# Block diagonal weights in the delta stage, gate statistics of three streams taken during it, FIR taps on three engines, spectral folding in 36 pieces

### What does this kernel compute?

```python
# q, k, v = silu(causal conv of hs @ Wq, Wk, Wv); 4 heads of 32; beta = sigmoid(hs @ Wb)
# _delta_chunkwise: 16 chunks of 32 tokens; q, k normalised; v, kb = v * beta, k * beta
A = where(tri_lo_strict, kb @ k.T, 0)
inv = solve_triangular(eye + A, eye)          # in each chunk and head
u, w = inv @ v, inv @ kb
for each chunk:                               # S: 32 x 32 state of a head
    attn = where(tri_lo, q_i @ k_i.T, 0)
    u_i = u_i - w_i @ S
    o = q_i @ S + attn @ u_i
    S = S + k_i.T @ u_i
local_short, local_long = fir(v, 5 taps), fir(v, 64 taps)
stats = mean, var, mean|x|, norm of each of (local_short, local_long, delta_out, v), by head
probs = softmax((gelu([hs, stats] @ mlp_w1 + b1) @ mlp_w2 + b2) / temp) * (1 - 2 * .08) + floor
o = probs . (local_short, local_long, delta_out, v) + sigmoid(conv_res_logit) * local_short
out = rmsnorm(o) @ Wo
```

### What does the change do?

- The products axr, wu and kwu and the z of levels 2 and 3 take one matmul per chunk, whose weights are a 128x128 block diagonal over the four heads. ScalarE writes those blocks into slots that GpSimd zeroed. The identity of a level is put into the PSUM bank by a bf16 matmul ahead of z, so that the mask is one VectorE operation. The product of level 1 and the transposes of k are laid out anew.
- ScalarE copies y out while VectorE transposes it.
- Of the 64 taps, 14 go to VectorE, 10 to ScalarE (product) and GpSimd (sum), and 40 stay on TensorE, as 10 groups, 3 of them in the inputs stage. The 5 short taps move to the inputs stage. v is projected ahead of q and k.
- Mean, squares and magnitudes of the short, long and v streams, and the W1x products, are done on TensorE within the delta stage, among wu, kwu and the chain. The gate stage adds the delta stream alone, with its activation tables loaded ahead.
- The folding of the spectral weights is 36 operations of 512 columns, in eight places of the gate and feed-forward stages; its third row of 2048 is scaled by ScalarE as before.
- Of the spectral weights 2 taps of 5 are loaded at the start, 3 after the shifted copies of v; the other late weights after the delta stage.

The diff, cut:

```diff
 def l0_inputs(nc, m, d):
+        load_taps(sp, m, d, FW_FIRST, TAPS)
+        sp.wait_ge(m.marks["delta"], 1)
+        load_later(sp, m, d)
...
+        yield 24
+        long_taps(nc, pe, m, GROUPS_BETWEEN["inputs"], m.marks["taps_done"])
...
+        for k in range(FIR_S):     # vector: the 5 short taps
...
+        near_taps(nc, v, m, V_BETWEEN["inputs"])
...
-        nc.vector.transpose(m.s(KT), m.s(KN))
-        nc.vector.transpose(m.s(KBT), m.s(KB))
+V_BETWEEN = {"inputs": 5, "level": (1, 1, 1), "xr": 4, "wu": 2}
+G_BETWEEN = {"gram": 2, "copied": (4, 2, 0), "xr": 0, "wu": 2}
+GROUPS_BETWEEN = {"inputs": 3, "xr": 2, "axr": 2, "wu": 3}
-GROUPS_BETWEEN = {"z": (0, 1, 2), "y": (0, 1, 2), "xr": 2, "axr": 2, "wu": 3, "kwu": 3}
 def l0_delta(nc, m):
+        def by_blocks(bank, blocks, rhs, g):
+            for n in chunks(g):
+                last = nc.tensor.matmul(halves(bank)[:, :, cols(n % GRP)], blocks[:, n, :, :], rhs[:, :, cols(n)], start=True, stop=True)
+            return last
...
-            paired(AXR_PS[g], NAT, XR, g).then_inc(S["axr"], 1)
+            by_blocks(AXR_PS[g], nat_blocks, XR, g).then_inc(S["axr"], 1)
...
+        pe.wait_ge(S["abs_sq"], 4)
+        for s, first in ((0, True), (3, False)):
+            for what in ("mean", "sq"):
+                stream_stat(nc, m, what, s, start=first)
...
-            paired(WU_PS[g], XTST, R, g).then_inc(S["wu"], 1)
+            by_blocks(WU_PS[g], xt_blocks, R, g).then_inc(S["wu"], 1)
...
+            if n <= 12:            # within the chain
+                hidden(nc, m, (n - 1) // 4, 128 * ((n - 1) % 4), 128 * ((n - 1) % 4) + 128)
+            if n in FL_STATS_AT:
+                pe.wait_ge(S["abs_sq"], 6)
...
-                link(nc.vector.tensor_tensor(ch(m.s(WST)[:, gc]), ch(m.ps[Z_PS[g]][:, gc]), gmask(f"level{s}"), ALU.mult))
-                nc.vector.tensor_tensor(ch(m.s(ZST)[:, gc]), ch(m.s(WST)[:, gc]), gmask("ident_st"), ALU.add).then_inc(S["z_plus"], 1)
+                nc.vector.tensor_tensor(ch(m.s(ZST)[:, gc]), ch(m.ps[Z_PS[g]][:, gc]), gmask(f"level{s}"), ALU.mult).then_inc(S["z_plus"], 1)
 def l0_gate(nc, m):
-        for s in range(4):
-            nc.tensor.matmul(m.ps[0][0:16, :], sel[:, 16 * s:16 * s + 16], streams[s], start=(s == 0), stop=(s == 3))
...
-        for h in range(4):
-            nc.tensor.matmul(m.ps[3 + h][:, :], m.W("W1x"), m.h, start=True, stop=False)
+        stream_stat(nc, m, "mean", D_STREAM, stop=True).then_inc(S["mean"], 1)
+        pe.wait_ge(S["squared"], 1)
+        stream_stat(nc, m, "sq", D_STREAM, stop=True).then_inc(S["sq_sum"], 1)
+        pe.wait_ge(S["abs"], 1)
+        stream_stat(nc, m, "abs", D_STREAM, stop=True).then_inc(S["abs_sum"], 1)
 def fold_weights(nc, m, d):
+    GATE, FFN = 142, 195
+    ROOM = ((GATE + 1, 3), (GATE + 14, 9), (GATE + 32, 4), (GATE + 46, 4), (GATE + 48, 2), (FFN + 0.5, 3), (FFN + 6, 5), (FFN + 8.5, 6))
```

More of the change, by code:

```diff
@@ L36 @@
 LAG = 14
-STAGE_SEMS = 34
+STAGE_SEMS = 38
 GELU_TANH = "gelu_and_others"
+SQRT = "sqrt_and_others"
 LN_EXP = "natural_log_exp_and_others"
@@ L350, in load_all, with load_taps, load_later @@
     sp.dma_start(two(BASIS_AT)[:, 0:768], d["basis"]).then_inc(n["basis"], 16)
-    sp.dma_start(m.fw, d["fw"].rearrange("p (t k n) -> p t k n", t=TAPS, k=4)).then_inc(n["taps_fft"], 16)
+    load_taps(sp, m, d, 0, FW_FIRST)
+FW_FIRST = 2
+def load_taps(sp, m, d, first, end):
+    src = d["fw"].rearrange("p (t k n) -> p t k n", t=TAPS, k=4)
+    sp.dma_start(m.fw[:, first:end, :, :], src[:, first:end, :, :]).then_inc(m.loads["taps_fft"], 16)
+def load_later(sp, m, d):
+    n = m.loads
     sp.dma_start(m.w[:, W_FIRST:], d["w"][:, W_FIRST:]).then_inc(n["w_rest"], 16)
@@ L466, in raw_taps, with tap_input, long_taps, near_taps @@
     return m.work[:, TAP_W, 0:4 * FIR_L].rearrange("p (q k) -> p q k", q=4)
+def tap_input(m, n, k):
+    vp = m.work[:, VS:VS + 2, :].rearrange("p a n -> p (a n)")
+    return vp[:, 64 - (n - 1) + k:64 - (n - 1) + k + L]
+def long_taps(nc, pe, m, k, done):
+    if k and not m.fir_groups:
+        pe.wait_ge(m.marks["tap_weights"], 4)
+        pe.wait_ge(m.loads["shifted"], 16 * 4 * SHIFTS)
+    for j in range(m.fir_groups, m.fir_groups + k):
+        back = SHIFTS * (FIR_L // SHIFTS - 1 - j)
+        for q in range(4):
+            last = nc.tensor.matmul(m.ps[FIR_PS][32 * q:32 * q + 32, :], stacked_taps(m)[:, q, j, :], shifted_values(m)[:, q, REACH - back:REACH - back + L],
+                                    start=(j == 0), stop=(j == FIR_GROUPS - 1))
+    m.fir_groups += k
+    if k and m.fir_groups == FIR_GROUPS:
+        last.then_inc(done, 1)
+def near_taps(nc, v, m, k):
+    for j in range(m.v_taps, m.v_taps + k):
+        tap, acc = FIR_L - 1 - j, m.s(V_SUM)
+        w = m.W("fir_l")[:, tap:tap + 1]
+        if j == 0:
+            nc.vector.tensor_scalar(acc, tap_input(m, FIR_L, tap), w, None, ALU.mult).then_inc(m.marks["near_taps"], 1)
+        else:
+            v.wait_ge(m.marks["near_taps"], j)
+            nc.vector.scalar_tensor_tensor(acc, tap_input(m, FIR_L, tap), w, acc, ALU.mult, ALU.add).then_inc(m.marks["near_taps"], 1)
+    m.v_taps += k
+def by_head_blocks(m, slot):
+    return m.work[:, slot:slot + 4, :].rearrange("p a n -> p (a n)").rearrange("p (c q t) -> p c q t", q=H, t=32)
+def streams_of(m):
+    vs = m.work[:, VS:VS + 2, :].rearrange("p a n -> p (a n)")[:, 64:64 + L]
+    return m.s(SHORT), m.s(FL), m.s(DELTA), vs
+def stream_stat(nc, m, what, s, first=0, end=L, start=False, stop=False):
+    bank, row, src = {"mean": (MEAN_PS, 0, streams_of(m)[s]), "sq": (SQ_PS, 32, m.s(STREAM_SQ[s])), "abs": (ABS_PS, 64, m.s(STREAM_ABS[s]))}[what]
+    return nc.tensor.matmul(m.ps[bank][row:row + 16, first:end], m.T("stat_sel")[:, 16 * s:16 * s + 16], src[:, first:end], start=start, stop=stop)
+def hidden(nc, m, h, first=0, end=L):
+    return nc.tensor.matmul(m.ps[HID_PS[h]][:, first:end], m.W("W1x"), m.h[:, first:end], start=(first == 0), stop=False)
 def st_over_chunks(mask):
@@ L514, in tensor @@
             nc.tensor.matmul(m.ps[1 + i][:, :], m.T("head_ones"), m.s(slot), start=True, stop=True).then_inc(S["norms"], 1)
+            if i == 0:
+                pe.wait_ge(m.loads["w_first"], 16)
+                nc.tensor.matmul(m.ps[0][:, :], m.W("Wb"), m.h, start=True, stop=True).then_inc(S["qkv"], 1)
+        yield 24
+        long_taps(nc, pe, m, GROUPS_BETWEEN["inputs"], m.marks["taps_done"])
     def scalar(a, S):
@@ L554, in vector @@
                 v.wait_ge(m.loads["taps"], 16)
-                for p in range(3):
+                for p in (2, 0, 1):
                     nc.vector.tensor_tensor(m.qkvw[:, p, :, :], prep_of(m)[:, 128 * p:128 * p + 128].unsqueeze(1).to_broadcast([128, 4, 128]),
                                             m.work[:, TAPS_AT + p, :].rearrange("p (j n) -> p j n", j=4), ALU.mult).then_inc(S["qkvw"], 1)
+        yield 16
+        v.wait_ge(m.marks["values"], 1)
+        v.wait_ge(m.loads["w_first"], 16)
+        for k in range(FIR_S):
+            if k == 0:
+                tap = nc.vector.tensor_scalar(m.s(SHORT), tap_input(m, FIR_S, k), m.W("fir_s")[:, k:k + 1], None, ALU.mult)
+            else:
+                link(tap)
+                tap = nc.vector.scalar_tensor_tensor(m.s(SHORT), tap_input(m, FIR_S, k), m.W("fir_s")[:, k:k + 1], m.s(SHORT), ALU.mult, ALU.add)
+        near_taps(nc, v, m, V_BETWEEN["inputs"])
         yield 20
@@ L608, in l0_delta @@
     low, high = m.T("row_low")[:, 0:1], m.T("row_high")[:, 0:1]
-    FIR_PS = 6
-    tap_input = lambda n, k: vp[:, 64 - (n - 1) + k:64 - (n - 1) + k + L]
+    eye, eye_st = m.eye[:, 0:128], m.eye[:, 128:160].unsqueeze(1).to_broadcast([128, GRP, 32])
     def tensor(pe, S):
         yield 0
[L614 to L628, removed]
+        taps = lambda k: long_taps(nc, pe, m, k, m.marks["taps_done"])
         def by_head(out, slot, n, rhs):
@@ L704, in tensor @@
             last = by_head(m.ps[GS_PS][:, cols(n)], ZST, n, state(n))
-        last.then_inc(S["o"], 1)
+            if n == NCH - 1:
+                last.then_inc(S["o"], 1)
+            if n == GRP:
+                pe.wait_ge(S["au_sb"], 2)
+            if n <= 12:
+                hidden(nc, m, (n - 1) // 4, 128 * ((n - 1) % 4), 128 * ((n - 1) % 4) + 128)
+            if n in FL_STATS_AT:
+                pe.wait_ge(S["abs_sq"], 6)
+                part = FL_STATS_AT.index(n)
+                for what in ("mean", "sq", "abs"):
+                    stream_stat(nc, m, what, 1, 256 * part, 256 * part + 256)
+        hidden(nc, m, 3)
     def vector(v, S):
@@ L709, in vector @@
         link = linker(v, S["link"])
-        taps = [(m.s(SHORT), tap_input(FIR_S, k), m.W("fir_s")[:, k:k + 1], k == 0) for k in range(FIR_S)]
-        done = [0]
-        def fir_tap(k):
-            for acc, src, w, first in taps[done[0]:done[0] + k]:
-                if first:
-                    nc.vector.tensor_scalar(acc, src, w, None, ALU.mult).then_inc(S["fir_acc"], 1)
-                else:
```

(94 more changed lines are left out.)

291 lines of the change are left out of this document (176 added, 115 removed).

### Where does the old version spend its time?

One profiled execution on the slowest core, in us unless ns is written; L12 is line 12 of the kernel. 1 busy time (PEld: TensorE's weight loads), 2 busy tenths in 40 slices (PEclk: granted clock), 3 DMA queues, 4 the chain that ended last, 5 costly groups with the idle time before them and its releaser, 6 DMA issues. The chain is left out here.

```text
span 475.8 us, 7428 instructions; the slowest of 8 cores (460.5 to 475.8 us)
## 1 busy us (share of the span) xinstructions
PE 370.6 (78%) x2924; PEld 202.8 (43%) x2924; DVE 279.2 (59%) x504; ACT 193.8 (41%) x338; POOL 127.1 (27%) x130
## 2 busy tenths in 40 slices
PE   3945479869865648889999899975746796999794
PEld 0414244532521215466765247510123464767472
DVE  2049331248752139868898966799632444876573
ACT  2141001212802336656456544585245454544341
POOL 0500000000000000889987955786400000000000
PEclk9997598958955588988888788886755578999898
DMA  7999300000000000287330600000000000000000
GB/s 211 349 331 311 76 4 4 4 3 3 1 0 0 0 1 0 68 242 177 90 88 1 160 18 0 1 1 1 0 0 0 2 0 1 1 0 0 9 4 11
DMA packets 6631, 25.85 MB, mean 54 GB/s; under 512 B 2106, under 2 KB 2362, under 8 KB 6084
## 3 DMA queue, kind: packets, MB, share of 16 engines
q1 hardware_dynamic: 6596, 25.38, 18.6%
HBM read 20.27 MB, written 1.84 MB: 46 GB/s over the span
## 5 line engine op out<-in xcount | busy, mean ns | idle before, releaser
L1574 DVE TENSOR_TENSOR_SCAN work<-ps,work 128x512 f32<-128x512 f32 x64 | 77.9, 1218 | 17.4 <-issue 14.9
L1629 POOL TENSOR_TENSOR work<-work 128x512 f32<-128x512 f32 x63 | 79.5, 1271 | 25.0 <-DVE work L1574 22.8
L1453 PE MATMUL ps<-work 128*128 128x263 f32 (+1 forms) x204 | 57.1, 443 | 0.0
L1543 ACT ACTIVATE ps<-work,decay_rates 128x512 f32<-128x512 f32 x64 | 44.0, 690 | 18.2 <-DVE work L1574 15.2
L1453 PEld LDWEIGHTS ps<-work 128*128 128x128 f32 x204 | 45.0, 222 | 13.2 <-issue 3.7
L634 PE MATMUL ps<-work 32*32 32x32 f32 (+1 forms) x1768 | 30.5, 222 | 21.0 <-issue 9.1
L1562 DVE TENSOR_TENSOR work<-work,ps 128x512 f32<-128x512 f32 x64 | 42.4, 664 | 3.6 <-PE ps L1399 3.6
L1794 PE MATMUL ps<-work,weights 128*128 128x256 f32 x160 | 41.5, 405 | 2.4 <-DVE work L1836 2.1
L634 PEld LDWEIGHTS ps<-work 32*32 32x32 f32 x1768 | 26.3, 121 | 33.5 <-issue 21.7
L1794 PEld LDWEIGHTS ps<-work,weights 128*128 128x128 f32 x160 | 31.2, 201 | 10.9 <-issue 4.8
L1230 POOL MEMSET work<- 128x8 f32 x1 | 0.1, 107 | 127.7 <-DVEq L250 127.7
(11 more groups left out here) (333 smaller groups left out, 596.5 us busy)
## 6 DMA issues: line engine op xcount, KB each, us to landing
work<-scan_rows SPq DMA_DIRECT2D x48, 128.0 KB, 3.3
work<-in_fw_dram SPq DMA_DIRECT2D x1, 5120.0 KB, 26.4
weights<-in_w_dram SPq DMA_DIRECT2D x1, 3263.5 KB, 36.7
work<-work SPq DMA_DIRECT2D x16, 128.0 KB, 2.3
scan_rows<-work SPq DMA_DIRECT2D x3, 512.0 KB, 4.1
work<-work SPq DMA_DIRECT2D x16, 71.5 KB, 18.6
work<-in_time_dram SPq DMA_DIRECT2D x1, 1036.0 KB, 39.3
dft_chan_inv<-in_inv_dram SPq DMA_DIRECT2D x1, 1024.0 KB, 42.9
```

The costliest lines, as they stand in the source:

```text
L1453: last = nc.tensor.matmul(bank(unit)[:, 0:width[kind]], ps[j][0], ps[j][1], start=(j == 0), stop=(j == len(ps) - 1))
L1543: nc.scalar.activation(da_of(i)[:, :], m.s(pair_of(i)[0]), ACT.Exp, scale=m.a_rep[:, c:c + 1]).then_inc(S["da"], 1)
L1574: nc.vector.tensor_tensor_scan(h_of(i)[:, s], da_of(i)[:, s], dbu_of(i)[:, s], 0.0, ALU.mult, ALU.add).then_inc(S["h"], 1)
L1629: nc.gpsimd.tensor_tensor(hc(i), h_of(i), m.s(C_CREP + i // GROUP % 2), ALU.mult).then_inc(S["hc"], 1)
```

### How fast was the old version?

| | us |
|---|---|
| median of 3 runs | 476.65 (476.45 to 477.64) |
| profiled execution: its own time | 477.63 |
| profiled execution: span of its slowest core | 475.8 |
| inputs, to the first matmul of the delta stage | 0 to 35.1 |
| delta stage, to the first operation of the gate | 35.1 to 105.3 |
| gate stage, to the first matmul of the feed-forward's norm | 105.3 to 152.5 |
| all that follows | 152.5 to 475.8 |

### What was predicted before the run?

Stages were taken to run one after another, so savings on a stage's own chain (TensorE's in the gate) move the end. 476.65 less 16 (gate) and 5.5 (delta stage) gave 455 us, range 446 to 464.

### Did it help?

Faster: a run takes 5.1% less time than it did.

| | before | after |
|---|---|---|
| median, us | 476.65 (476.45 to 479.66, 5 runs) | 463.86 (452.32 to 466.51, 5 runs) |
| ratio of the times | | 0.9491 (0.9422 to 0.956) |
| profiled execution: own time, span | 477.63, 475.8 | 453.76, 452.0 |

The change made the kernel faster, but by less than the ratio says: in some executions of either kernel some cores are granted 0.77 of full clock instead of 0.87 from 209 us on, which costs 13.6 us; all runs of before in this table are of that kind, by their times, and neither of the two of after that the ratio takes is. Compared alike, 464.0 us (median of five runs of before, on another chip) stand against 453.0 (the two of after). From the first scan to the end, cores at the higher clock took 252.8 us before and 252.9 after.

A forecast was written before the change was run, and what follows sets the result against it.

The forecast's parts named there:

- The gate's 16 us: Gate stage: the first W1s product 14 us earlier, and 2 us given back by small fold pieces before the softmax.
- all 14 to the work moved ahead: Gate stage: only three delta-stream statistics products remain, so the first W1s product comes some 3.5 us in, 14 us earlier.
- The delta stage's 5.5 us: Delta stage: net gain of about 5.5 us after its gains and its costs.
- Fewer of the stops, perhaps 5: Delta stage: fewer stops within a run of small matmuls, one of them 4.2 us long; perhaps 5 us gained.
- Six tap groups off TensorE 5: Delta stage: six filter tap groups leave TensorE, a gain of 5 us.
- Block products, 5 on the path: Delta stage cost: 160 loads of 128x128 weights replace 640 small records, 18 us against 10, 5 ending on the path.
- The price of 113 ns per record: Delta stage: time assumed for each load of 128x128 weights in the block products, taken from the earlier profile.
- Early statistics and W1x pieces, 4 and 4: Delta stage costs: early statistics add 4 us; W1x pieces and statistics inside the chain of 0.64 us steps another 4.
- the copies' 18.6 us: Inputs stage: shifted copies took 18.6 us to land; the slower case had them hold TensorE for 10 us.
- Two transposes moved off its start 1.5: Delta stage: two transposes no longer stand at its start, a gain of 1.5 us.
- should fit VectorE's waits: Folding of spectral weights: its pieces were expected to fit VectorE's waits; no cost was put in the sum.
- 21.5 us forecast: Whole kernel: the gate's 16 us and the delta stage's 5.5 us, taken off 476.65 us.

### Why was the prediction right in its direction, and where its parts were wrong?

**What made the kernel faster** is the way in which the gate's statistics are summed and when. The sums for mean, squares and magnitudes now go to three different groups of PSUM rows, and TensorE runs sums of different groups at the same time; and three of the four streams are summed in the delta stage. From the delta stage's last add to the first W1s product, the gate's first matmul that needs the statistics, it took 18.5 us before and takes 5.1 now. With all statistics back in the gate it took 12.6. With all sums also in the same rows it took 18.0, in one execution; the same 24 records then took 11.81 us instead of 7.49 (one core each; 13.0 against 7.6 by the medians of eight). So, undone in this order, 7.5 us are the move and 5.4 the rows. At the first scan both together are worth 9.3 us of the 13.4 by which it moved, as the statistics cost the delta stage some 3 us; the medians of the times lie 12.8 apart. The other 4.1 are, by medians of the starts, the softmax 2.1 (0.3 of it one operation less, the rest the fold in small pieces), a delta stage that without the statistics ends 3.5 us sooner than before, and 1.6 at the gate's start (0.5 when counted core by core), less 3.0 that were given back behind the softmax. None of these was undone by itself.

The Trainium skill, page "TensorE: Matmul & The Clock Gate", section "Why this matters for your kernels", says that matmuls with few outputs run concurrently when each is put at another multiple of 32 PSUM partitions, and gives 2.38 times for three such. The runs here agree in kind and show 1.58 times on the two cores named (11.81 to 7.49 us; 1.7 by the medians) for sums of 16 rows, in an order in which the three aren't always side by side.

**The gate's 16 us** came: 14.0 from the last add of the delta stage to W1s and 2.1 from there to the softmax. But the prediction put all 14 to the work moved ahead, priced at the rows of before. The new row addresses in the call were not read, so that the size was right by luck, with some two fifths of its reason missing: moved with the sums already concurrent, the work is worth 7.5 us there, at a cost of 3.1 in the delta stage, and the rows are worth 5.4.

**The delta stage's 5.5 us did not come**: its end moved by 0.3. (From its first Gram product to its last add it is 1.5 us shorter, but it starts 1.0 us later.) The steps of that sum, one by one:

- "Fewer of the stops, perhaps 5": this failed. Stops over 0.8 us became fewer, two on each core where there were 2 to 7, but they sum to 5.9 us where it was 5.6. The first small products of level 1 stop for 2.2 to 5.7 us, and a second time for about 2. With the 3 MB load of spectral weights moved behind the filter, the first stop vanished and the stage ended 5.8 us earlier, 1.4 of them because it also began earlier. The change had kept that load at the start of the stage. The DMA trace points to late instructions: all 206 stops of this kind in the eight kernels' traces end 1.2 to 1.6 us after a 16 KB packet of the instruction queue has landed, and with the 3 MB in flight the stage's first such packet started 3.7 to 7.0 us after the first Gram product instead of 1.1 to 1.6.
- "Six tap groups off TensorE 5": the sum has no term for where the other ten groups stand, and that is its largest error. The wide groups between the levels held the clock up. Before, the half clock ended at 58 to 62 us; without them it lasts to 66 to 72 us, and from 45 to 65 us it is 0.50 on every core, with TensorE recorded busy for 17.9 to 20.0 of the 20 us and each 32-column record of block z (the block product of a level) at 215 ns. With the ten groups put back mostly among the levels, the clock there was 0.76 to 1.00, a block z took 3.76 us instead of 6.87, and the stage ended 7.2 us earlier though the same matmuls ran (2.3 of it ahead of the stage, which three groups no longer delay). The blocks did not bring the clock down: without any of them it was 0.50 to 0.53. What the six groups themselves gave was not tried.
- Block products, 5 on the path: right in size, by luck. The price of 113 ns per record holds at full clock (118 measured for 64 columns); z ran at 215. With all products by head again, the stage ended 5.0 us earlier (4.0 counted from its first product) and not more, because the small ones bring 7 or 8 stops on each core, 14.1 us in all.
- Early statistics and W1x pieces, 4 and 4: too dear. Taking both out gave 3.1 (2.7 counted from the stage's first product). The eight records of means and squares run two at a time, 1.89 us in all, and a step of the chain went from 0.64 to 0.675 us only, since the pieces fit into VectorE's half of it.
- A gain not foreseen: before, the first tap group waited 1.9 to 6.3 us for the shifted copies in the delta stage. The prediction used the copies' 18.6 us only as the way to a slower end; in fact they land in 2.3 us now, and TensorE waits 2.7 to 2.9 us for them in the inputs stage.
- "Two transposes moved off its start 1.5" was spent on tap groups in the inputs stage: the Gram products begin 1.0 us later than they did.

Up to the sum behind axr the stage is 4.3 us ahead of before, and it loses 4.0 of them from there to its end, in the block products of wu and kwu, the statistics and the chain.

The Trainium skill, page "TensorE: Matmul & The Clock Gate", section "HAM oscillation — how this bites in real kernels", tells of idle gaps between bursts that bring the clock back to half rate. The trace agrees in part: after the change the clock fell to half at 39 to 43 us, on seven of the cores during the first stop and on the eighth 1.3 us behind it. But with the groups among the levels three cores kept the full clock through stops of 2.1 to 2.9 us, and after the change the half clock went on over 20.00 us that are recorded busy, so neither the stops nor a busy TensorE row alone told the clock.

**Folding pieces "should fit VectorE's waits"**: mostly. Between the softmax and the feed-forward's end 2.4 us were given back, 1.5 of them ahead of the add to x, where two pieces stand on VectorE, the first of which waited 2.40 us for a load. Another 0.6 went up to the scan; what took these last parts was not tried. The sum had nothing for them.

So of 21.5 us forecast the first scan shows 13.4: 5.2 are missing in the delta stage and 3.0 were given back behind the softmax. The range held the time by 0.14 us, which is luck: a gate gain of the right size, for a reason in part other than the one given, stood beside a delta gain that was not there.

### What carries over to other kernels?

Read the addresses in a changed call as closely as its order: where an output lies in PSUM decided here whether three sums ran one after another or together. Before wide matmuls are moved off TensorE, look at the granted clock of the stretch: if narrow ones remain, their price has to be taken from rows at the clock that they will then have. And a stop that waits for nothing in the profile is worth a look at the instruction queue in the DMA trace, and a try with the large load beside it moved; with fewer TensorE instructions there were fewer of them, 2 on a core against 7 or 8.

### What did the runs show of the hardware?

- A TensorE that is recorded busy 20.00 of 20.00 us, most of it in matmuls of 32 columns with 128x128 weights, stood at 0.50 of full clock; with 32x32 products in their place, busy for 12.6 to 14.9 us, at 0.50 to 0.53; with 512-column matmuls among the block products at 0.86 on the core shown, and the same 32 records took 3.76 us instead of 6.87.
- With z by head, long runs of 32x32 matmuls stop after every 127 or 128, for 0.6 to 1.9 us, without a wait that the profile names. All 206 stops of this kind over 0.8 us in the eight traces end 1.2 to 1.6 us after a 16 KB packet of the instruction queue has landed. With a load of 3 MB in flight the first stop was 2.2 to 5.7 us, and without it there was none at that place.
- Sums that start at PSUM rows 0, 32 and 64 ran concurrently in fp32: 24 records in 7.49 us, and 11.81 with all in rows 0 to 15 (7.6 and 13.0 by the medians of eight cores).
